# Attended values of a linear attention with tokens on the partitions and one denominator per head

### Which function is being tuned?

```python
def _L0_xattn_ref(query, kv, Wq, Wg, bg, Wkv, Wo):      # query: layernorm(x)
    EPS, NUM_HEADS = 1e-06, 16
    def _feature_map(x):
        return jnp.where(x > 0, x + 1.0, jnp.exp(x))
    q = query @ Wq.T
    gate = jax.nn.sigmoid(query @ Wg.T + bg)
    k, v = jnp.split(kv @ Wkv.T, 2, axis=-1)
    q, k, v = ...                                        # 16 heads of 16; feature map on q and k
    kv_summary = jnp.einsum('bhsd,bhse->bhde', k, v)
    k_sum = k.sum(axis=-2)
    z = 1.0 / (jnp.einsum('bhld,bhd->bhl', q, k_sum)[..., None] + EPS)
    attn = jnp.einsum('bhld,bhde->bhle', q, kv_summary) * z
    return attn * gate @ Wo.T                            # heads merged again; added to x
```

### Which lines change?

The attended values are computed with tokens on the partitions: the query features are the stationary operand (64 columns for each batch), and the moving operand has 128 columns of masked summary and eight columns of key sums, one for each head. Denominators are then 128x16 for a pair instead of 128x256. Both batches of a pair are attended in slot 2 of the next pair, the values are divided, turned back on TensorE in slot 4, gated in slot 5 and projected in slot 6, with the residual in slot 7. The projection goes to the second half of ps_y instead of ps_x, and the waits of the sums' transpose and of the queries on TensorE change with it.

```diff
@@ -103,14 +103,15 @@
         fk_hi, fk_lo = sb("fk_hi", [SP_, 2, 2, D], F32R), sb("fk_lo", [SP_, 2, 2, D], F32R)
         gsum = sb("gsum", [P, DC, GW])
         gsumT = sb("gsumT", [P, DC, D])
-        kv = sb("kv", [P, DC, P])
-        ks = sb("ks", [P, DC, P])
+        NH = P // HD
+        kvs = [sb(f"kvs{h}", [P, DC, P + NH]) for h in range(2)]
         xn = sb("xn", [P, D])
         xnT = sb("xnT", [P, DC, P])
         eq = sb("eq", [P, 2, DC, P])
         qT = sb("qT", [P, DC, P])
         gate = sb("gate", [P, DC, P])
-        den = sb("den", [P, DC, P])
+        den = sb("den", [P, DC, NH])
+        att = sb("att", [P, DC, P])
         ag = sb("ag", [P, DC, P])
 
         ps_t = pb("ps_t", [P, DC, 512])
@@ -131,6 +132,9 @@
         def g_view(p, h):
 
             return ps_g if h == 1 or isinstance(p, int) and p == 0 else ps_t
+
+        att_view = ps_y[:, :].rearrange("p (k d) -> p k d", k=DC)[:, :, 0:P + NH]
+        head_cols = mem["head_mask"][:, :].rearrange("p (g e) -> p g e", e=HD)[:, :, 0]
 
         def w_view(i):
 
@@ -148,6 +152,7 @@
         gT_done, gT_copied = sem("gsumT_done"), sem("gsumT_copied")
         kv_done, kv_ready = sem("kv_done"), sem("kv_ready")
         att_done, att_step, ag_ready = sem("att_done"), sem("att_step"), sem("gated_ready")
+        att_ready, attT_done = sem("att_ready"), sem("attT_done")
         out_done, x_ready = sem("out_done"), sem("x1_ready")
         xn_ready, xnT_done, xnT_copied = sem("xn_ready"), sem("xnT_done"), sem("xnT_copied")
         qg_done, qg_exp, q_step, q_ready = sem("qg_done"), sem("qg_exp"), sem("q_step"), sem("q_ready")
@@ -388,19 +393,25 @@
                                                 mem["wvT"][:, c, k * P:(k + 1) * P], start=c == 0, stop=c == DC - 1)
                 last.then_inc(kv_done, 1)
 
-            def attend(b, h, pairs):
-                pe.wait_ge(kv_ready, b + 1)
+            def attend(pairs):
+                pe.wait_ge(kv_ready, pairs * 2)
                 pe.wait_ge(q_ready, pairs)
-                cols = slice(h * HALF, (h + 1) * HALF)
                 for k in range(DC):
-                    nc.tensor.matmul(y_view[:, k, 0, cols], kv[:, k, :], qT[:, k, cols], start=True, stop=True)
-                    last = nc.tensor.matmul(y_view[:, k, 1, cols], ks[:, k, :], qT[:, k, cols], start=True, stop=True)
+                    for h in range(2):
+                        cols = slice(h * HALF, (h + 1) * HALF)
+                        last = nc.tensor.matmul(att_view[cols, k, :], qT[:, k, cols], kvs[h][:, k, :], start=True, stop=True)
                 last.then_inc(att_done, 1)
+
+            def turn_attention(pairs):
+                pe.wait_ge(att_ready, pairs)
+                for k in range(DC):
+                    last = nc.tensor.transpose(ps_y[:, k * P:(k + 1) * P], att[:, k, :], mem["ident"][:, :])
+                last.then_inc(attT_done, 1)
 
             def project_out(pairs):
                 pe.wait_ge(ag_ready, pairs)
                 for k in range(DC):
-                    last = nc.tensor.matmul(ps_x[:, 0:D], ag[:, k, :], mem["woT"][:, k, :], start=k == 0, stop=k == DC - 1)
+                    last = nc.tensor.matmul(ps_y[:, D:2 * D], ag[:, k, :], mem["woT"][:, k, :], start=k == 0, stop=k == DC - 1)
                 last.then_inc(out_done, 1)
 
             def norm_transpose(p):
@@ -434,14 +445,14 @@
                         elif j == 1:
                             summary(p * 2 - 1)
                         elif j == 2:
-                            attend(p * 2 - 1, 1, p)
-                        elif j == 5:
+                            attend(p)
+                        elif j == 4:
+                            turn_attention(p)
+                        elif j == 6:
                             project_out(p)
                     if j == NJ:
                         if first:
                             pe.wait_ge(w_copied, 4)
-                        else:
-                            pe.wait_ge(x_ready, p)
                         sums_transpose(p * 2)
                     elif j == NJ + 1:
                         summary(p * 2)
@@ -450,10 +461,8 @@
                         norm_transpose(p)
                     elif j == NJ + 3:
                         if not first:
-                            pe.wait_ge(ag_ready, p)
+                            pe.wait_ge(x_ready, p)
                         queries_gates(p)
-                    elif j == NJ + 5:
-                        attend(p * 2, 0, p + 1)
 
             pe.wait_ge(ident_ready, 1)
             transpose_context(0, 0)
@@ -466,7 +475,8 @@
             over_pairs(pe, body)
             sums_transpose(B - 1)
             summary(B - 1)
-            attend(B - 1, 1, NP)
+            attend(NP)
+            turn_attention(NP)
             project_out(NP)
 
         @block.scalar
@@ -617,34 +627,37 @@
                 dve.wait_ge(fhi_done, p * JP + j + 1)
                 nc.vector.tensor_tensor(fk_lo[:, j % 2], fk[:, j % 2], fk_hi[:, j % 2], ALU.subtract).then_inc(flo_done, 1)
 
-            def spread_summary(b):
+            def spread_summary(b, h):
                 if isinstance(b, int) and b == 0:
                     dve.wait_ge(mask_steps, 4)
                 dve.wait_ge(kv_done, b + 1)
+                to = kvs[h]
+                nc.vector.tensor_tensor(to[:, :, 0:P], ps_x[:, 0:D].rearrange("p (k d) -> p k d", k=DC),
+                                        mem["head_mask"][:, :].unsqueeze(1).to_broadcast([P, DC, P]), ALU.mult)
                 for k in range(DC):
-                    nc.vector.tensor_tensor(kv[:, k, :], ps_x[:, k * P:(k + 1) * P], mem["head_mask"][:, :], ALU.mult)
-                    last = nc.vector.tensor_scalar(ks[:, k, :], mem["head_mask"][:, :], gsum[:, k, D:D + 1], None, ALU.mult)
+                    last = nc.vector.tensor_scalar(to[:, k, P:P + NH], head_cols, gsum[:, k, D:D + 1], None, ALU.mult)
                 last.then_inc(kv_ready, 1)
 
-            ATT_STEPS = 5
-
-            def denominators(q):
-                dve.wait_ge(att_done, q * 2 + 2)
-                nc.vector.tensor_scalar(den[:, :, :], y_view[:, :, 1, :], ATT_EPS, None, ALU.add).then_inc(att_step, 1)
+            ATT_STEPS = 2
+
+            def attention(q):
+                dve.wait_ge(att_done, q + 1)
+                nc.vector.tensor_scalar(den[:, :, :], att_view[:, :, P:P + NH], ATT_EPS, None, ALU.add).then_inc(att_step, 1)
                 dve.wait_ge(att_step, q * ATT_STEPS + 1)
-                nc.vector.reciprocal(den[:, 0, :], den[:, 0, :]).then_inc(att_step, 1)
+                nc.vector.reciprocal(den[:, :, :], den[:, :, :]).then_inc(att_step, 1)
+                dve.wait_ge(att_step, q * ATT_STEPS + 2)
+                nc.vector.tensor_tensor(att[:, :, :].rearrange("p k (g e) -> p k g e", e=HD),
+                                        att_view[:, :, 0:P].rearrange("p k (g e) -> p k g e", e=HD),
+                                        den[:, :, :].unsqueeze(3).to_broadcast([P, DC, NH, HD]), ALU.mult).then_inc(att_ready, 1)
 
             def gated(q):
-                nc.vector.reciprocal(den[:, 1, :], den[:, 1, :]).then_inc(att_step, 1)
-                dve.wait_ge(att_step, q * ATT_STEPS + 3)
-                nc.vector.tensor_tensor(ag[:, :, :], y_view[:, :, 0, :], den[:, :, :], ALU.mult).then_inc(att_step, 1)
-                dve.wait_ge(att_step, q * ATT_STEPS + 4)
-                nc.vector.tensor_tensor(ag[:, :, :], ag[:, :, :], gate[:, :, :], ALU.mult).then_inc(ag_ready, 1)
-                nc.vector.engine_nop().then_inc(att_step, 1)
+                dve.wait_ge(attT_done, q + 1)
+                nc.vector.tensor_tensor(ag[:, :, :], ps_y[:, 0:D].rearrange("p (k d) -> p k d", k=DC), gate[:, :, :], ALU.mult)\
+                    .then_inc(ag_ready, 1)
 
             def residual(q):
                 dve.wait_ge(out_done, q + 1)
-                nc.vector.tensor_tensor(mem["xs"][:, q, :], ps_x[:, 0:D], mem["xs"][:, q, :], ALU.add).then_inc(x_ready, 1)
+                nc.vector.tensor_tensor(mem["xs"][:, q, :], ps_y[:, D:2 * D], mem["xs"][:, q, :], ALU.add).then_inc(x_ready, 1)
                 dve.wait_ge(x_ready, q + 1)
                 nc.vector.memset(mem["wait_slot"][:, 0:1], 0.0)
                 nc.vector.bn_stats(mem["x1_bn"][:, q, :], mem["xs"][:, q, :])
@@ -682,19 +695,19 @@
                     if first and j == NJ + 1:
                         row_scales()
                     if j == 2 and not first:
-                        spread_summary(p * 2 - 1)
+                        spread_summary(p * 2 - 1, 1)
                     elif j == NJ + 2:
-                        spread_summary(p * 2)
+                        spread_summary(p * 2, 0)
                     if not (last and j + 1 >= JP):
                         feature(p, j + 1)
                     if by_hand(p, j + AHEAD_T) or (j + AHEAD_T) % 2 and not (last and j + AHEAD_T >= JP):
                         context_low(p, j + AHEAD_T)
```

(10 more changed lines are left out.)

### What did one profiled run look like?

The page is one execution under the profiler, slowest core; times in us unless marked ns, Lnnn a source line. Parts: engine busy times, 40 slices in busy tenths (PEclk is TensorE's granted clock), DMA queues, the critical chain, the costliest instruction groups (busy, mean ns, idle before and its releaser), DMA issues. The chain is left out here.

```text
span 1538.6 us, 35702 instructions
## 1 busy us (share of the span) xinstructions
PE 1379.9 (90%) x11215; PEld 1231.8 (80%) x11215; DVE 1267.9 (82%) x2989; ACT 987.2 (64%) x2085; POOL 676.6 (44%) x952
## 2 busy tenths in 40 slices
PE   7899999999999999999628999999996799999994
PEld 6899999999999999999518999999994455555552
DVE  5888888888888888898688999999964677777774
ACT  5777888887878888877417777777752333333331
POOL 3355554555455545544344444454423334334321
PEclk9999999999999999999658999999997999999997
DMA  7678777878777777785054766767656799999960
GB/s 168 165 203 221 205 221 203 222 201 222 203 222 205 221 204 220 204 223 139 13 206 149 239 214 219 240 197 244 205 157 157 192 253 256 249 259 259 243 175 10
DMA packets 174679, 308.19 MB, mean 200 GB/s; under 512 B 13556, under 2 KB 123468, under 8 KB 174633
## 3 DMA queue, kind: packets, MB, share of 16 engines
q1 hardware_dynamic: 165369, 292.42, 67.2%
q0 software_dynamic: 3552, 9.70, 3.0%
q10 hardware_dynamic: 5712, 5.51, 1.0%
HBM read 250.96 MB, written 56.62 MB: 200 GB/s over the span
## 5 line engine op out<-in xcount | busy, mean ns | idle before, releaser
L268 POOL TENSOR_TENSOR ctx_lo<-ctx_first,ctx_hi 125x512 fp32r<-125x512 f32 x192 | 238.6, 1243 | 369.3 <-ACT ctx_hi L503 369.3
L55 PE MATMUL ps_k<-wk_hi,cT_hi 128*128 128x256 f32 x768 | 230.0, 299 | 18.1 <-POOL cT_lo L276 13.1
L618 DVE TENSOR_TENSOR fk_lo<-fk,fk_hi 125x512 fp32r<-125x512 f32 x192 | 184.0, 958 | 55.1 <-ACT fk_hi L511 51.8
L56 PE MATMUL ps_k<-wk_lo,cT_hi 128*128 128x256 f32 x768 | 215.1, 280 | 0.0
L57 PE MATMUL ps_k<-wk_hi,cT_lo 128*128 128x256 f32 x768 | 215.1, 280 | 0.0
L511 ACT ACTIVATE fk_hi<-fk 125x512 fp32r<-125x512 f32 x192 | 120.5, 627 | 119.6 <-DVE fk L612 119.6
L1158 POOL CAST wo_hi<-wo 128x256 fp32r<-128x256 f32 x231 | 110.7, 484 | 173.6 <-PE ps_h L57 173.5
L55 PEld LDWEIGHTS ps_k<-wk_hi,cT_hi 128*128 128x128 f32 x768 | 145.8, 190 | 27.7 <-issue 25.3
L1274 ACT ACTIVATE ex_h<-ps_h,bias 128x256 f32<-128x256 f32 x231 | 110.2, 477 | 74.1 <-PE ps_h L57 68.4
L57 PEld LDWEIGHTS ps_k<-wk_hi,cT_lo 128*128 128x128 f32 x768 | 146.0, 190 | 0.0
L56 PEld LDWEIGHTS ps_k<-wk_lo,cT_hi 128*128 128x128 f32 x768 | 145.9, 190 | 0.0
(11 more groups left out here) (329 smaller groups left out, 4366.0 us busy)
## 6 DMA issues: line engine op xcount, KB each, us to landing
ctxT<-squares SPq DMA_DIRECT2D x240, 192.0 KB, 3.2
cT_in<-ctxT SPq DMA_DIRECT2D x60, 768.0 KB, 4.7
ctx_first<-in_ctx SPq DMA_DIRECT2D x63, 672.0 KB
wi<-in_L_ffn_Wi SPq DMA_DIRECT2D x21, 1408.0 KB, 7.9
wo<-in_L_ffn_Wo SPq DMA_DIRECT2D x21, 1408.0 KB, 9.3
cT_back<-ctxT SPq DMA_DIRECT2D x30, 768.0 KB, 5.9
ctx_second<-in_ctx SPq DMA_DIRECT2D x24, 896.0 KB
c_ctx<-in_ctx SPq DMA_DIRECT2D x24, 896.0 KB
```

Source lines behind the costliest of these rows:

```text
L55: nc.tensor.matmul(out, lhs[0], rhs[0], start=start, stop=False)
L56: nc.tensor.matmul(out, lhs[0], rhs[1], start=False, stop=False)
L268: nc.gpsimd.tensor_tensor(mem["ctx_lo"][:, j % 3, :, 0:D], rows(j), mem["ctx_hi"][:, j % 3, :, 0:D], ALU.subtract).then_inc(clo_done, 1)
L618: nc.vector.tensor_tensor(fk_lo[:, j % 2], fk[:, j % 2], fk_hi[:, j % 2], ALU.subtract).then_inc(flo_done, 1)
```

### What were the times without the change?

| what | value |
|---|---|
| median of 3 runs | 1540.55 us (1536.78 to 1540.77) |
| profiled execution, its own time | 1540.37 us |
| profiled execution, span | 1538.6 us |
| TensorE busy, whole span | 1379.9 us (90%) |
| VectorE busy, whole span | 1267.9 us (82%) |
| ScalarE busy, whole span | 987.2 us (64%) |
| GpSimd busy, whole span | 676.6 us (44%) |
| first product of the queries, one pair and the next | 329.86 and 373.97 us |
| end of the first layer's last operation on VectorE | 744.6 us |
| VectorE's product of mask and key sums (L626), mean of one, 100 to 700 us | 566 ns |

### Did it help?

The kernel now needs 0.67% less time.

| | kernel before | changed kernel |
|---|---|---|
| median | 1540.55 us (5 runs, 1536.78 to 1541.38) | 1529.47 us (5 runs, 1528.03 to 1531.68) |
| ratio, 95% interval | | 0.9933 [0.9918, 0.9948] |
| profiled execution: own time, span | 1540.37 us, 1538.6 us | 1531.68 us, 1529.9 us |
| TensorE, VectorE, ScalarE busy | 1379.9, 1267.9, 987.2 us | 1369.3, 1216.8, 990.0 us |
| start of the queries, one pair and the next | 329.86, 373.97 us | 326.33, 369.84 us |

The change is 11 us faster, 0.7%. The first layer ends 8.8 us earlier and the whole span is 8.7 us shorter, so the later layers neither took nor gave anything. VectorE is relieved of 51 us and TensorE of 10.6 us, yet a pair of batches, the unit of the first layer, is shorter by only 0.6 us (44.11 against 43.51 us; 0.55 us as the mean of 13 pairs).

The account below looks back on a forecast made before the run. The prediction took TensorE to bound the stage, busy 95.64 of 100 us. Its terms, 7 + 5.5 + 5 + 2, made nearly 20 us; with 17 taken it forecast 1523 us, range 1511 to 1535 us.

Parts of the forecast that it names:

- the one put first: First layer, VectorE: loses two reciprocals over 128 elements, 0.95 us each, named ahead of its mask and denominator work.
- 0.48 us less TensorE work per pair, 7 us: First layer, TensorE: products removed 1.62 us, new ones 0.94, turns about 0.2; net 7 us over fifteen pairs.
- the wait of the sums' transpose goes, 0.38 us per pair, 5 to 6 us: First layer, TensorE: the sums' transpose no longer waits for the residual; 0.38 us per pair, 5 to 6 us.
- VectorE's relief is mostly off the path; 5 us for it: First layer: VectorE has about 3 us less per pair, mostly off the path; 5 us counted as gain.
- the wait for cT_lo that was to shrink: TensorE stands 0.86 us per pair for GpSimd's cT_lo, which follows VectorE; some of this counted on within 5 us.
- the stage's last, serial attention gets 2 us shorter: End of the first layer: the last attention, which runs serially, gets about 2 us shorter.
- neither the new turn nor the moved projection adds a wait: TensorE: each comes ahead of a product already waiting for the same slot of VectorE, so no wait is added.
- the way to the slower side that was named: TensorE waits 1.5 us at the turn in each of sixteen pairs, ending at 1545 us; chance of slower 0.04.
- some will be given back in the slot that loses its products: Slot losing its products: VectorE and ScalarE may become the limit; 17 us taken of nearly 20.

### Why was the prediction right in its direction and range, and which terms missed?

The prediction said 1523 us, from a sum of nearly 20 us with 17 taken. Measured were 1529.47 us, 11 us faster, inside the range. The direction held. Of the four terms of the sum the largest, 7 us for less work on TensorE, was worth nothing, and this is most of what the forecast was off by; the range of 24 us was wide enough to hold the result all the same. The term for the removed wait was too large by about 2 us; the terms for VectorE and for the last attention had about the right size, though VectorE's came from another part of its work than the one put first.

**The main cause.** The gain has three sources. First, the wide mask work of slot 2 became small: key sums for eight heads instead of 128 columns, which stood ahead of the key features that ScalarE waits for. ScalarE's high half of the key features then starts 0.3 us earlier (17.64 against 17.98 us after the pair's queries), and so does what follows on ScalarE and GpSimd. TensorE waits for GpSimd at the ends of slots 3 and 5, and passes slots 2 to 5 in 14.43 us instead of 14.76 us. It gains this in slot 5: in slot 3 GpSimd's operation starts earlier, but takes 1.72 us instead of 1.27 us. With the masks of slot 2 and a reciprocal in slot 3 put back, results unused, the changed kernel took 1535.75 us; with the reciprocal alone put back it took 1529.41 us. So the masks are worth 6.3 us beside the reciprocal by the medians, and 5 us by the length of a pair; without the reciprocal they were not tried. Second, the shift of projection and residual by one slot: applied alone to the kernel before, it gave 3.1 us (1535.76 against 1538.83 us; the interval of the ratio, 0.997 to 0.9994, allows 1 to 5 us). Third, the serial attention at the end of the layer got about 2 us shorter, as told below. Together these are 10 to 11.4 us of the 11.1 us, which is as close as the intervals allow.

**Step "0.48 us less TensorE work per pair, 7 us".** Missed whole: it is worth nothing. With eight instructions put back in slot 11 the changed kernel took 1528.99 us, and with the new products issued twice in slot 2 it took 1528.28 us, against 1529.47 us without either. In the kernel before, the products in slot 11 ended just when cT_lo, the low half of the turned rows that GpSimd makes for the next key products, was ready: the timeline had no idle time there, and that was read as "TensorE is the limit". Behind the busy time stood a wait, and it became visible as 0.60 us once the products had left. The sum took work off a place without asking what else was due at its end. The size of the products was off too: the new ones take 0.61 us and not the estimated 0.94 us, and that changed nothing either.

**Step "the wait of the sums' transpose goes, 0.38 us per pair, 5 to 6 us".** The wait did go. The shift of the projection that removed it gave 0.24 us per pair and 3.1 us in all. The projection had filled a wait for cT_lo in slot 5: without it TensorE stood 0.66 us there, and the projection's time came on top in slot 6. Slot 8 became 0.54 us shorter by the same shift, which the prediction did not have.

**Step "VectorE's relief is mostly off the path; 5 us for it".** The size was about right: 5 to 6.3 us were measured for the masks of slot 2 beside the reciprocal. But the part was not the one that the prediction put first. It began with the reciprocals, and these have slack: two of them put back in slot 4 gave 1525.81 us, one in slot 3 gave 1529.41 us. And the wait for cT_lo that was to shrink, 0.86 us in slot 3, grew to 1.0 us, while two more of the kind came up in slots 11 and 5 (26.3 us in all against 11.3 us between 100 and 700 us).

**Step "the stage's last, serial attention gets 2 us shorter".** Right, though the profiled execution of the changed kernel hides it: from the last queries to the layer's end it took 18.16 us before and 17.95 us after. There TensorE's granted clock took most of the gain. The changed kernel, and then the changed kernel with the wide masks put back in slot 8, which has the same list of instructions on TensorE; both windows begin 4.2 us after the last queries, with the last transpose of the sums in the first and the last summary in the second (columns: stretch, length, busy us and instructions of TensorE matmul, weight load, VectorE, ScalarE, GpSimd, granted clock, DMA share, GB/s):

```profile
722.00:725.00 3.00, 1.97 (x14) 1.76 (x15) 0.29 (x1) 0.60 (x1) 0.00 (x0) 0.98 0.02 5
725.00:728.00 3.00, 2.31 (x11) 1.91 (x10) 0.00 (x0) 0.60 (x1) 0.00 (x0) 0.50 0.01 3
```

```profile
724.20:727.20 3.00, 1.96 (x14) 1.75 (x15) 0.30 (x1) 0.60 (x1) 0.00 (x0) 1.00 0.02 5
727.20:730.20 3.00, 1.56 (x12) 1.13 (x10) 0.70 (x3) 0.60 (x1) 0.00 (x0) 1.00 0.01 3
```

After the same work in the first window, the clock is 0.50 (1.2 GHz) in the one execution and 1.00 (2.4 GHz) in the other, and the eight instructions of the last summary take 2.08 us and 1.16 us. Where the clock stayed at 1.00 the stretch from the last queries to the layer's end took 14.93 us, with the wide masks in slot 8 as with the two reciprocals in slot 4. The kernel before with the projection's shift alone, which still has the old attention, took 17.32 us for it, some 0.5 us of this because the clock fell during its last product. So the attention is shorter by about 2 us at the same clock. The profiled execution of the changed kernel, in which the clock fell early, is also the slowest of its five (1531.68 us). Why the clock fell there stays open; the products that left slot 11 are not enough to explain it, as they are missing from both executions.

**Step "neither the new turn nor the moved projection adds a wait".** Right: no wait on the turn or on the gated values shows in the pairs of the changed kernel, and the way to the slower side that was named, 1.5 us of wait at the turn, did not come.

**Step "some will be given back in the slot that loses its products".** Right in kind and far too small: nearly all of that slot's 0.81 us was given back (3.65 us before, 3.61 us after). TensorE waits for GpSimd there, whose two operations in a row begin when ScalarE's high half of the context rows is done.

Two reciprocals in slot 4 cost nothing and perhaps gave 3 us. The trace shows how: they hold back VectorE's low half of the key features, which now starts 0.9 us behind GpSimd's cT_lo of slot 5 and not 0.15 us ahead of it, and cT_lo takes 1.29 us there instead of 1.74 us. The pair got shorter by 0.19 us. Whether the kernel is faster by it stays open, as the intervals of the two overlap.

### What carries over to other kernels?

Where short products stand ahead of a wait on another engine, "no idle time" does not show that they are on the path: look at when the operand that comes next is ready, and count a removed product only from there on. In a loop where four engines feed each other, price what delays the operation that the next engine waits for (here the masks ahead of the key features), and not the engine's total: VectorE had 51 us less to do and the kernel became 11 us faster, part of it for other reasons, and 1.9 us per pair put back on VectorE in slot 4 cost nothing. A part put back alone can move nothing because a neighbour rearranges; put parts back together before calling them free. And where one profiled execution stands for a stage, look at its granted clock before taking its length for the kernel's.

### What did the runs show of the hardware?

**Products of 64 stationary columns overlap in pairs.** The eight instructions of the new products (two batches, outputs in different halves of the partitions, 136 moving columns) take 0.61 us, 0.076 us each. Eight of 128 stationary and 128 moving columns take 0.89 us, 0.11 us each. The trace has the start of each instruction: two at a time start within 0.007 us of each other, and the last three such pairs follow each other every 0.116 us, about the time of one instruction of 128 stationary columns. The ends cost more than in the kernel before: the first instruction starts 0.21 us behind the one ahead of it, and the next key product 0.21 us behind the last one, against 0.12 and 0.08 us for the old products. The Trainium skill, page "TensorEngine Tiling (Array Packing)", section "Tiling Modes", says that different tiles can run weight loads and matmuls in parallel, with two tiles for 64 columns. This case's trace agrees: 1.9 times as many instructions in a time within the group, and 1.5 times over all eight with both ends.

**Who starts first decides how long VectorE and GpSimd take beside each other.** GpSimd's timeline of the changed kernel in slots 11 and 3, and then VectorE's in slot 3:

```profile
333.16 1.28 POOL L281 TENSOR_TENSOR cT_lo<-cT_in,cT_hi 128x512 fp32r<-128x512 f32 x1
...
346.35 1.20 POOL L273 TENSOR_TENSOR ctx_lo<-ctx_first,ctx_hi 125x512 fp32r<-125x512 f32 x1 [3.18 <-ACT ctx_hi L513]
347.51 1.72 POOL L281 TENSOR_TENSOR cT_lo<-cT_in,cT_hi 128x512 fp32r<-128x512 f32 x1
```

```profile
347.35 0.75 DVE L628 TENSOR_TENSOR fk_lo<-fk,fk_hi 125x512 fp32r<-125x512 f32 x1
```

GpSimd's cT_lo takes 1.28 us, but 1.72 us where VectorE's fk_lo (the low half of the key features) started 0.16 us ahead of it. In the kernel before, GpSimd was first at this place, and fk_lo took 1.51 us instead of 0.69 us:

```profile
351.38 1.27 POOL L276 TENSOR_TENSOR cT_lo<-cT_in,cT_hi 128x512 fp32r<-128x512 f32 x1
351.69 1.51 DVE L618 TENSOR_TENSOR fk_lo<-fk,fk_hi 125x512 fp32r<-125x512 f32 x1
```

The changed kernel has both orders: in 2 of its 13 pairs fk_lo started behind cT_lo, cT_lo took 1.28 us and fk_lo 1.39 and 1.49 us, and slot 3 took 3.74 us instead of 4.15 to 4.21 us. The Trainium skill, page "SBUF — State Buffer", section "Who interferes with whom", says: "Issue order, not op shape, decides who blocks." The traces agree. It is also why the reciprocal in slot 3 made that slot shorter: it let GpSimd go first.
